# Second mode layer: each head's product on its own 32x32 tile of the array's diagonal, weights stationary

### Which function is being tuned?

```python
x_freq = jnp.fft.rfft2(x, axes=(-2, -1)).reshape(B, 4, 32, 256, 129)
weight = weight_real + 1j * weight_imag            # (4, 32, 32, 64, 33)
active = jnp.einsum('bhiXY,hioXY->bhoXY', x_freq[:, :, :, :64, :33], weight)
# out_freq is zero elsewhere
x_out = jnp.fft.irfft2(out_freq, s=(256, 256), axes=(-2, -1)) + bias
```

### What was edited?

Each head's product of a mode runs on its own 32x32 tile of the array: its weights (32x32) are the stationary operand, its 8 columns of modes (re and im of 4 batches) the moving one, and the result lands in PSUM on the head's own partitions. There are two such matmuls for each head and mode, 264 a row instead of 66. GpSimd scales all 128 partitions in one operation of each kind, into a tile that needs no zeros. The transposes, the head copies and the memsets are gone; the mask is applied straight out of PSUM. There are four buffers of weights, scaled modes and PSUM instead of two, and each engine's loop but ScalarE's has four rows in its body.

```diff
--- before.py
+++ after.py
@@ -669,22 +669,19 @@
         def sb(name, shape):
             return ctx.enter_context(nc.sbuf_tensor(name, shape, F32))
 
-        ROWS, HEADS, HC = 2, 4, C // 4
-        PARTS, PER_PART = 3, KY // 3
+        ROWS, HEADS, HC = 4, 4, C // 4
         w = [[sb(f"w1_row{j}{r}", [P, KY, HC]) for r in "ri"] for j in range(ROWS)]
 
-        scaled = [sb(f"scaled{j}", [P, KY, 3, HEADS, B]) for j in range(ROWS)]
-        turned = [sb(f"turned{j}", [HC, KY, 2, HEADS, B]) for j in range(ROWS)]
-        added = [sb(f"added{j}", [P, B, 2, KY]) for j in range(ROWS)]
-        twice = [sb(f"twice{j}", [P, B, RI]) for j in range(ROWS)]
-        ps = [[ctx.enter_context(nc.psum_tensor(f"mix1_ps{j}{t}", [HC, PER_PART, HC], F32)) for t in range(PARTS)]
-              for j in range(ROWS)]
+        scaled = [sb(f"scaled{j}", [P, KY, 3, B]) for j in range(ROWS)]
+        added = [sb(f"added{j}", [P, B, 2, KY]) for j in range(2)]
+        twice = sb("twice", [P, B, RI])
+        ps = [ctx.enter_context(nc.psum_tensor(f"mix1_ps{j}", [P, KY, 2, B], F32)) for j in range(ROWS)]
         loaded = [[sem(f"w1_loaded{j}{r}") for r in "ri"] for j in range(ROWS)]
-        zeroed, staged, mixed, steps, back, headed, copied = (
-            sem(n) for n in ("scaled_zeroed", "mix1_staged", "mix1_mixed", "mix1_steps", "mix1_turned", "mix1_headed",
-                             "mix1_copied"))
+        staged, begun, mixed, steps, copied = (
+            sem(f"mix1_{n}") for n in ("staged", "begun", "mixed", "steps", "copied"))
         block = ctx.enter_context(nc.Block())
-        STEPS = 4
+        STEPS, LEAD = 4, 16
+        TURNS = KX // ROWS
 
         def row_of(k):
             return spec[:, :, bass.ds(k, 1), :].rearrange("p b o r -> p b (o r)")
@@ -694,7 +691,7 @@
 
         @block.sync
         def _(sp):
-            with sp.Fori(0, KX // ROWS) as i:
+            with sp.Fori(0, TURNS) as i:
                 for j in range(ROWS):
 
                     sp.wait_ge(mixed, reusable(i * ROWS + j, ROWS))
@@ -704,96 +701,72 @@
 
         @block.gpsimd
         def _(po):
-            for j in range(ROWS):
-                nc.gpsimd.memset(scaled[j][:], 0.0).then_inc(zeroed, 1)
-            po.wait_ge(zeroed, ROWS)
             start(po, staged)
-            with po.Fori(0, KX // ROWS) as i:
+            with po.Fori(0, TURNS) as i:
                 for j in range(ROWS):
 
                     po.wait_ge(mixed, reusable(i * ROWS + j, ROWS))
-                    for h in range(HEADS):
-                        s = head(h)
-                        row = row_of(i * ROWS + j)[s]
-                        nc.gpsimd.tensor_tensor(
-                            scaled[j][s, :, 1:3, h, :].rearrange("p y r b -> p b r y"),
-                            row.rearrange("p b (r y) -> p b r y", r=2),
-                            inv[s].unsqueeze(2).unsqueeze(3).broadcast_to([HC, B, 2, KY]), ALU.mult)
-                        last = nc.gpsimd.tensor_tensor(
-                            scaled[j][s, :, 0, h, :].rearrange("p y b -> p b y"), row[:, :, KY:RI],
-                            neg_inv[s].unsqueeze(2).broadcast_to([HC, B, KY]), ALU.mult)
-                    last.then_inc(staged, 1)
+                    row = row_of(i * ROWS + j)
+                    nc.gpsimd.tensor_tensor(
+                        scaled[j][:, :, 1:3, :].rearrange("p y r b -> p b r y"),
+                        row.rearrange("p b (r y) -> p b r y", r=2),
+                        inv.unsqueeze(2).unsqueeze(3).broadcast_to([P, B, 2, KY]), ALU.mult)
+                    nc.gpsimd.tensor_tensor(
+                        scaled[j][:, :, 0, :].rearrange("p y b -> p b y"), row[:, :, KY:RI],
+                        neg_inv.unsqueeze(2).broadcast_to([P, B, KY]), ALU.mult).then_inc(staged, 1)
 
         @block.tensor
         def _(pe):
             start(pe, mixed)
-            with pe.Fori(0, KX // ROWS) as i:
+            with pe.Fori(0, TURNS) as i:
                 for j in range(ROWS):
+                    k = i * ROWS + j
                     for r in range(2):
                         pe.wait_ge(loaded[j][r], i * 16 + 16)
-                    pe.wait_ge(staged, done(i * ROWS + j))
-
-                    pe.wait_ge(back, reusable(i * ROWS + j, ROWS))
+                    pe.wait_ge(staged, done(k))
+
+                    pe.wait_ge(steps, k * STEPS + (LEAD + 1 - ROWS * STEPS))
+                    pe.sem_inc(begun, 1)
                     for n in range(KY):
-                        out = ps[j][n // PER_PART][:, n % PER_PART, :]
-                        by_ri = scaled[j][:, n].rearrange("p t h b -> p (t h b)")
-                        nc.tensor.matmul(out, by_ri[:, 16:48], w[j][0][:, n, :], start=True, stop=False)
-                        last = nc.tensor.matmul(out, by_ri[:, 0:32], w[j][1][:, n, :], start=False, stop=True)
+                        for r in range(2):
+                            for h in range(HEADS):
+                                by = scaled[j][head(h), n, 1 - r:3 - r, :].rearrange("p t b -> p (t b)")
+                                last = nc.tensor.matmul(ps[j][head(h), n].rearrange("p t b -> p (t b)"),
+                                                        w[j][r][head(h), n, :], by, start=r == 0, stop=r == 1)
                     last.then_inc(mixed, 1)
 
         @block.scalar
         def _(sc):
-            start(sc, headed, copied)
-            with sc.Fori(0, KX // ROWS) as i:
-                for j in range(ROWS):
-                    k = i * ROWS + j
-                    sc.wait_ge(back, done(k))
-
-                    sc.wait_ge(copied, reusable(k, ROWS))
-                    for h in range(HEADS):
-                        last = nc.scalar.copy(added[j][head(h)].rearrange("p b r y -> p r b y"),
-                                              turned[j][:, :, :, h, :].rearrange("p y r b -> p r b y"))
-                    last.then_inc(headed, 1)
-
-                    sc.wait_ge(steps, k * STEPS + STEPS)
+            start(sc, copied)
+            with sc.Fori(0, KX // 2) as i:
+                for j in range(2):
+                    k = i * 2 + j
+                    sc.wait_ge(steps, k * STEPS + STEPS + LEAD)
                     nc.scalar.copy(row_of(k), added[j][:].rearrange("p b r y -> p b (r y)")).then_inc(copied, 1)
 
         @block.vector
         def _(ve):
             tt = nc.vector.tensor_tensor
-            start(ve, back)
-
-            def turn_back(k, j):
-                ve.wait_ge(mixed, done(k))
-
-                ve.wait_ge(headed, reusable(k, ROWS))
-                for t in range(PARTS):
-                    out = turned[j][:, PER_PART * t:PER_PART * (t + 1)].rearrange("p y r h b -> p (y r h b)")
-                    last = nc.vector.transpose(out, ps[j][t][:].rearrange("p y o -> p (y o)"))
-                last.then_inc(back, 1)
-
-            def sums(k, j):
-                def link(ins, n):
-                    ins.then_inc(steps, 1)
-                    ve.wait_ge(steps, k * STEPS + n)
-
-                ve.wait_ge(headed, done(k))
-                flat = added[j][:].rearrange("p b r y -> p b (r y)")
-                mask = herm[:, bass.ds(k, 1), :, :].rearrange("p o r y -> p o (r y)").broadcast_to([P, B, RI])
-                link(tt(flat, flat, mask, ALU.mult), 1)
-                link(nc.vector.scalar_tensor_tensor(out=twice[j][:], in0=row_of(k), scalar=2.0, in1=flat,
-                                                    op0=ALU.mult, op1=ALU.add), 2)
-                link(tt(twice[j][:], twice[j][:], flat, ALU.mult), 3)
-                link(nc.vector.tensor_reduce(change[:, :, bass.ds(k, 1)], twice[j][:], AX.X, ALU.add), 4)
-
-            turn_back(0, 0)
-            with ve.Fori(0, KX // ROWS - 1) as i:
+            ve.sem_inc(steps, LEAD)
+
+            with ve.Fori(0, TURNS) as i:
                 for j in range(ROWS):
-                    turn_back(i * ROWS + j + 1, (j + 1) % ROWS)
-                    sums(i * ROWS + j, j)
-            turn_back(KX - 1, 1)
-            sums(KX - 2, 0)
-            sums(KX - 1, 1)
+                    k = i * ROWS + j
+
+                    def link(ins, n):
+                        ins.then_inc(steps, 1)
+                        ve.wait_ge(steps, k * STEPS + (n + LEAD))
+
+                    ve.wait_ge(mixed, done(k))
+                    ve.wait_ge(copied, reusable(k, 2))
+                    rows = added[j % 2][:]
+                    flat = rows.rearrange("p b r y -> p b (r y)")
+                    mask = herm[:, bass.ds(k, 1), :, :].rearrange("p o r y -> p (o r) y").unsqueeze(1).broadcast_to([P, B, 2, KY])
+                    link(tt(rows, ps[j][:].rearrange("p y r b -> p b r y"), mask, ALU.mult), 1)
+                    link(nc.vector.scalar_tensor_tensor(out=twice[:], in0=row_of(k), scalar=2.0, in1=flat,
+                                                        op0=ALU.mult, op1=ALU.add), 2)
+                    link(tt(twice[:], twice[:], flat, ALU.mult), 3)
```

(1 more changed line is left out.)

### Where does the old version spend its time?

The page is one execution under the profiler, slowest core; times in us unless marked ns, Lnnn a source line. Parts: engine busy times, 40 slices in busy tenths (PEclk is TensorE's granted clock), DMA queues, the critical chain, the costliest instruction groups (busy, mean ns, idle before and its releaser), DMA issues. The chain is left out here.

```text
span 5156.6 us, 126913 instructions
## 1 busy us (share of the span) xinstructions
PE 4759.1 (92%) x40360; PEld 3637.5 (71%) x40360; DVE 3465.3 (67%) x6123; ACT 2778.9 (54%) x4892; POOL 2717.2 (53%) x2842
## 2 busy tenths in 40 slices
PE   2799999897776699999999999999789999999999
PEld 2799999797776588888888888888544444444444
DVE  7355455345665477777777777777677777777777
ACT  1122122233554366666666666666467777777777
POOL 4000000115771488888888888888344444444444
PEclk9999899898998899999999999999899999999999
DMA  0567465674551455555555555555655555555555
GB/s 4 161 184 207 130 202 172 254 270 142 193 193 60 146 166 175 176 167 174 177 166 173 177 167 172 178 166 171 209 177 199 206 194 203 196 202 204 196 200 191
DMA packets 740807, 915.26 MB, mean 177 GB/s; under 512 B 45047, under 2 KB 686712, under 8 KB 703608
## 3 DMA queue, kind: packets, MB, share of 16 engines
q1 hardware_dynamic: 740732, 914.33, 53.6%
HBM read 636.05 MB, written 278.13 MB: 177 GB/s over the span
## 5 line engine op out<-in xcount | busy, mean ns | idle before, releaser
L1725 POOL TENSOR_TENSOR qz<-q,inv_den 128x512 f32<-128x512 f32 x512 | 651.2, 1272 | 698.0 <-ACT inv_den L1712 698.0
L1266 PE MATMUL mid_ps<-toeplitz,u 128*128 128x256 f16 x6144 | 758.3, 273 | 0.5 <-issue 0.5
L1278 PE MATMUL y_ps<-toeplitz,mid 128*128 128x256 f16 x6144 | 754.4, 273 | 0.6 <-DVE mid L1359 0.6
L1199 POOL TENSOR_TENSOR v_norm<-v,channel_scalars 128x512 f32<-128x512 f32 x512 | 533.1, 1041 | 395.3 <-DVE v L1352 395.2
L1266 PEld LDWEIGHTS mid_ps<-toeplitz,u 128*128 128x128 f16 x6144 | 580.8, 98 | 115.7 <-issue 51.3
L1278 PEld LDWEIGHTS y_ps<-toeplitz,mid 128*128 128x128 f16 x6144 | 601.1, 98 | 70.4 <-DVE mid L1359 0.8
L1352 DVE SCALAR_TENSOR_TENSOR v<-field_ps,channel_scalars,xin 128x512 f32<-128x512 f32 x512 | 384.4, 751 | 343.0 <-PE field_ps L1252 338.4
L1214 POOL TENSOR_TENSOR u<-v_norm,u 128x512 f16<-128x512 f32 x512 | 593.1, 1158 | 40.0
L1322 ACT ACTIVATE conv_junk<-xout 128x512 f32<-128x512 f32 x512 | 323.5, 632 | 502.4 <-DVE xout L1370 502.4
L1738 DVE TENSOR_SCALAR q_relu<-q_ps,layer_biases 128x512 f32<-128x512 f32 x512 | 384.4, 751 | 306.6 <-ACT q_exp L1702 306.2
L1680 PE MATMUL den_ps<-q,w_den 128*128 128x512 f32 x1024 | 529.5, 599 | 10.2 <-DVE q L1748 10.0
(11 more groups left out here) (252 smaller groups left out, 8762.7 us busy)
## 6 DMA issues: line engine op xcount, KB each, us to landing
quad<-in_x SPq DMA_DIRECT2D x512, 256.0 KB, 3.8
xin<-in_x SPq DMA_DIRECT2D x512, 256.0 KB, 3.7
x<-xout SPq DMA_DIRECT2D x512, 256.0 KB, 3.4
att_in<-x SPq DMA_DIRECT2D x128, 1024.0 KB, 6.8
out<-att_out SPq DMA_DIRECT2D x128, 1024.0 KB, 4.8
w_row<-in_w SPq DMA_DIRECT2D x32, 2048.0 KB, 7.8
toeplitz<-kernel_parts SPq DMA_DIRECT2D x128, 384.0 KB, 4.0
sample_rows<-x SPq DMA_DIRECT2D x32, 1024.0 KB, 5.4
```

Of the source, the lines that this page charges most:

```text
L1199: return nc.gpsimd.tensor_tensor(out[:].rearrange("p t w -> p (t w)"), v[k % 4][:].rearrange("p t w -> p (t w)"), by, ALU.mult)
L1266: last = nc.tensor.matmul(ps_m[k % 2][:, m, :], u[k % 2][:, f, t, P * m:P * (m + 1)], matrix_rows(j, 0, g, t), start=t == 0 and (f, g) == ...
L1278: last = nc.tensor.matmul(ps_y[k % 2][:, m, :], mid[k % 2][:, f, t, P * m:P * (m + 1)], matrix_rows(j, 1, g, t), start=t == 0 and (f, g) = ...
L1725: nc.gpsimd.tensor_tensor(qz[k % 4][:], q[k % 4][:], inv_den[k % 2][:], ALU.mult).then_inc(scaled, 1)
```

### How long did it take before?

| | before |
|---|---|
| device time, median of 3 (range) | 5156.17 us (5137.98 to 5182.29) |
| the profiled execution: its own time | 5158.4 us |
| its span | 5156.6 us |
| TensorE matmul busy | 4759.1 us, 92% |
| VectorE busy | 3465.3 us, 67% |
| ScalarE busy | 2778.9 us, 54% |
| GpSimd busy | 2717.2 us, 53% |
| layer 1's products | 1209 to 1583 us of the span |
| granted TensorE clock, mean | 0.974 of full speed |

### What happened to the run time?

Change in run time: +13.7%.

| | before | after |
|---|---|---|
| device time, median | 5157.76 us (5137.98 to 5182.29, 4 runs) | 5867.49 us (5849.75 to 5873.61, 4 runs) |
| ratio | | 1.1368, 95% interval 1.1312 to 1.1423 |
| the profiled execution: its own time | 5158.4 us | 5849.75 us |
| its span | 5156.6 us | 5848.0 us |
| granted TensorE clock, mean | 0.974 | 0.891 |

The kernel is slower by 710 us. The loss lies in the changed stage: it grew from 374 to 1095 us, while what follows it takes 3573.6 us before (from 1583 us) and 3573 us after (from 2275 us). (In the profiled execution after, the stage began 29 us earlier; the change doesn't touch what runs ahead of it.) The windows of the kernel after, over the layer's products, answer to the earlier trace rows.

The account below looks back on a forecast made before the run. TensorE's stream of small products was taken to bound the changed stage, all other work lying under it: 528 pairs at 32.5 ns, halved, 8.6 us a row, 549 us for 374, so 5331 us; range 5045 to 5880.

Parts of the forecast that it names:

- the forecast of plus 175 us: Changed stage, 1209 to 1583 us before: predicted to take 549 us instead of 374, the kernel 5331 us.
- What bounds the stage before: Stage of 374 us, 64 rows: no engine fills it; TensorE is busy 287 us and waits mostly for transposes.
- What falls away: Per row, three transposes of 509 ns and four copies of 643 ns; GpSimd keeps some 70 of 279 us.
- The overlap of the tiles: TensorE's four diagonal tiles: about two run side by side, judged from 66x256 products at 71 against 137 ns.
- 32.5 ns of a wide pair: TensorE's busy 287 us before, less a 0.2 us tail a row, over 8448 pairs of weight load and matmul.
- The sum of 8.6 us a row: TensorE's new products: 528 pairs x 32.5 ns / 2 a row, 549 us for the stage.
- The upper bound: TensorE's tiles one after another: 17.2 us a row, 1098 us for the stage, the kernel 5880 us.
- The other side: All four tiles overlap, issuing free: 4.3 us a row, stage 275 us, kernel 5057; faster by over 1% had chance 0.32.

### Why the prediction missed the size

The main cause of the 710 us is the fetching of TensorE's instructions. The changed loop body has 4224 of them, it is loaded again on every pass, and a page of 16 KB with 128 pairs of weight load and matmul came only once in 3.6 us, while the four tiles of the array worked through it in 1.7. With the weights in three parts and one buffer of each kind, and the products, buffers and semaphores the same, the kernel took 5365 us with one row in TensorE's loop body and 5920 us with four: 555 us from the length of the body alone. The smaller part goes with the clock: without the fetches the kernel was still 208 us above the one before, at a granted clock of 0.50, and 32 columns a product in place of 8 brought the clock to 0.91 and took off 148 of them.

The direction (slower, with a chance of 0.58) was right and the time, 5867 us, lay inside the range of 5045 to 5880, near its upper end, but the forecast of plus 175 us was a quarter of the 710 that came. The step that failed is the sum for a row: it priced 528 pairs by their time in the array alone and put the fetching of their instructions at nothing. Point by point:

- **What bounds the stage before.** It was read as no engine full and TensorE waiting for transposes. Nothing after speaks against it.
- **What falls away.** Transposes, head copies and three quarters of GpSimd's work were said to leave the critical path. They did: VectorE fell from 225 to 119 us in the stage, GpSimd from 279 to 71.
- **The overlap of the tiles, said to be a factor of two.** This was too cautious. The prediction halved the 32.5 ns of a wide pair (128x32 weights, as before), to 16.3. At a granted clock of 0.50, wide pairs passed at two in 0.107 us (in the kernel before with 16 rows in TensorE's body, behind a jump back) and tile pairs at eight in 0.107 us: a factor of 4, all four tiles at once. As a row has four times the pairs, its products take the array as long as before at the same clock, and no less. With 32 columns and a clock of 0.91 a pair took 10.0 ns, tails included. The factor of two had been borrowed from f16 products into 64 partitions, two of which fill the array's 128 columns. The Trainium skill, "TensorE: Matmul & The Clock Gate", section "Part 3: Packing small matmuls — row/col tiling", says that matmuls on different 32x32 tiles run concurrently in the same array, and gives a measured speedup of 3.07 for four row tiles at 512 columns; the factor of 4 agrees with the first and is above the second.
- **The sum of 8.6 us a row.** This is the step that failed. It counted the products' time and nothing for their instructions. At 13.3 ns the 528 pairs of a row are 7.0 us; the row took 17.1. The missing term: 528 pairs are 1056 instructions, 4.1 pages, and at 3.6 us a page 14.9 us. The stage fetched 302 pages, more than the body's own 264, which is 4.7 a row and, at 3.6 us, the 17.1. The trace of the kernel before had a sign of it, though no price: 8448 pairs ran in the stage with 3 instruction packets, since a body of 528 instructions stays loaded, and the diff made the body eight times as long.
- **The upper bound, 17.2 us a row with no overlap.** The measured 17.1 us agrees by accident, and it is by that accident that the time fell inside the range. Read alone, it would seem to show that the tiles ran one after another; the pauses in the timeline say otherwise, and so does the kernel with one row in TensorE's body, 9.1 us a row with the same products. That kernel's 208 us above the one before lie near the forecast 175, but by luck too: its row is 7.3 us of products at half clock and 1.7 us of waits for single buffers, and not 8.6 us of half-overlapped products.
- **The other side, full overlap with free issue at 5057 us.** The tiles did overlap fully, but this left out the clock: its 32.5 ns a pair had been read at a granted clock of 0.96. The products of a row at 4.3 us are theirs at that clock, and 7.0 at half. With 8 columns the clock was 0.50 through the whole stage, in the changed kernel and also with one row in TensorE's body, without the pauses for pages. Giving each product of that one-row kernel 32 columns raised it to 0.91 and took 148 us off. So even without the fetches the change, as far as it was tried, was no gain: 1.038 of before with 8 columns, 1.0124 with 32.

On fetching, the Trainium skill, "Runtime: NRT & Kernel Launch", section "Instruction fetch mechanics", says that TensorE's instruction memory holds 128 KiB, 2048 instructions, is refilled in 16 KiB blocks of 256, and that crossing a block is mostly hidden. The traces agree with the block (16,384-byte packets, 128 pairs each) and with the capacity as far as it was tried: 1056 instructions stayed, 2112 didn't. They differ on "mostly hidden": that holds for the wide products within the loop body (the kernel before with 16 rows in TensorE's body, a block each 5.1 us, ratio 1.0065), and not at its jumps back, with some 7 us of pauses each, nor for the tiles, where each block came with a pause of 1.6 us or more, 2.0 in the mean.

Three things stay open. Whether the changed kernel's clock costs anything while the pages hold it back wasn't tried. The 61 us that the 32-column kernel still lies above before were only compared with its waits of about 1.5 us a row, not removed. And why a page takes 3.6 us to come isn't shown, only that it does.

### What carries over to other kernels?

Count the instructions of a loop body when a change makes products smaller and more numerous. Here a body of 1056 stayed loaded and one of 2112 did not, and past that TensorE got no more than 128 of the small pairs per 3.6 us, in the mean of the stage. Look for "issue" pauses that come after equal numbers of records, and for the instruction queue's packets. A stream of small products can also lose the clock: before counting on a narrow moving operand, read the granted clock of a stretch with that shape.

### What did the runs show of the hardware?

- An fp32 product leaves two weight loads and two matmuls, each an instruction of 64 bytes: 128 pairs to a page of 16,384 bytes.
- Pages of a running loop came at 3.5 to 3.9 us each, though in the changed kernel's stage the packets took 1.9% of the queues' time; that is an estimated 1.1 us a packet (0.019 x 16 x 1095 / 302). So most of a page's turn is not its transfer.
- Four diagonal 32x32 tiles passed a pair in 13.3 ns at a granted clock of 0.50, with 8 columns and with 32, where the 128x32 pairs took 53 ns; at 1.00 the tiles' 32-column pairs took 8.3 ns.
- Streaming 32 columns instead of 8 through the same tiles made the kernel faster by 148 us, by the clock: 0.91 granted for 0.50.
- With 16 rows in TensorE's body instead of two the kernel before lost 0.65%, 29 us. At each of its three jumps back TensorE paused twice, 6.4 to 7.4 us together, and the granted clock was 0.50 just behind; over the stage it was 0.92 where it had been 0.96. So a long body is not free even where the fetches inside it are hidden.
